# Six embedding fields looked up by matrix product instead of four, other blocks summed by rows, and the first half's layers spread over the second half

## The chip, the cores and the metric

The kernel runs on one core of a Trainium2 chip. The metric is the device time of one execution in microseconds; lower is better. Before the change three runs gave 242.49, 244.04 and 244.32 us (median 244.04).

## What is computed

For 512 samples, 32 embedding rows of 64 numbers are fetched, one from each of 32 tables (eight of the tables have 1000 rows, the others 1250 to 125000). Every one of the 496 pairs of fields gives one number through a 64x64 matrix of its own, and three dense layers follow:

```python
e = stack([tbl_f[ids[:, f]] for f in range(32)], axis=1)          # 512 x 32 x 64
pij = einsum('bpe,dpe,bpd->bp', e[:, rows], kernel, e[:, cols])   # 512 x 496 pairs
z = pij @ W.T + b                                                 # 512 x 256
h = relu(concat([z, dense_ctx], 1) @ W_top1 + b_top1)             # 272 -> 512
h = relu(h @ W_top2 + b_top2)                                     # 512 -> 256
y = h @ W_top3                                                    # 256 -> 1
```

Everything is float32.

## The kernel before

The batch is done in two halves of 256 samples (h = 0, 1). Two fields make a *couple*; there are 16 couples. `et` holds the embeddings transposed: 128 partitions are the two fields of a couple times 64, columns are samples.

**How embeddings arrive.** GpSimd fetches rows with indirect DMAs (L427), 128 rows of one field each, four to a couple and half, into `emb`; TensorE transposes a couple through PSUM (`transpose_couple`, L608, two matmuls) and ScalarE copies it to `et` (L448). In the first half two couples (fields 0, 1, 2, 5) come another way: their four tables are loaded whole, 125 partitions with 8 rows each (L388, L438); the ids are broadcast to 125 partitions (L434); VectorE compares the ids with the row numbers, one op for each of 8 blocks (L540), which makes one-hot tiles; and TensorE multiplies table blocks with them (`look_up`, L596), couple 0 first, then couple 1. ScalarE copies the result to `et` (L444).

**Steps.** A half has 64 steps. A step multiplies kernel weights with `et` (`contract`): four matmuls, which the trace records as eight passes (L643), or for a step *by rows* two matmuls, four passes (L636). The result lies in one of three PSUM slots of two banks, `T_SLOTS`. VectorE multiplies it with the other embedding (`multiply`: L523, by rows L513). Before a step, TensorE waits until the product three uses earlier has been taken from its slot. The products of steps not by rows are summed over partitions by TensorE (`sum_pairs`, L658), four steps at a time, 16 passes, into one PSUM bank, which ScalarE copies to `pij` (L469) after 32 steps. A product by rows has samples on partitions, and 16 sums of 64 numbers are taken along it: by ScalarE in four pieces of four ACTIVATEs with accumulation (L461), or by VectorE in one reduce (L529). Before, each half has 64 steps; 14 of the first half are by rows and 16 of the second, and the last two of these are VectorE's.

**Layers.** A half's pair sums are then transposed where they came by rows (`rows_out`, L619), multiplied with W (`z_early`, `z_late`, L667), and go through the layers `h1` (L705, L708), `h2` (L716) and `y` (L724). For the first half all of this is placed between steps of the second half (`MLP_AT`); for the second half it is the end of the program.

**What sets the order.** `make_plan` writes one list, `PLAN`, with every step, transposition (`couple`), sum, row reduction, and layer; each engine walks through this list in order and issues its own part, so a wait holds up all that stands behind it on the same engine. `ROW_BLOCKS`, `ROW_FROM` and `ROW_TO` say which steps go by rows and where they stand; pieces of ScalarE's row sums are due one to a step. `NEAR` and `COUPLE_LEAD` say how many steps ahead of its first use a couple is transposed: one step for couples below `NEAR` in the first half, else three, or directly behind sums of four steps that stand up to two steps earlier.

**Weights.** The 16 chunks of kernel weights (`kw`, 512 KB each, 128 partitions of 4 KB) are loaded by SyncE (L383) in both halves, into eight slots. Before, SyncE waits for all four tables before the first chunk; from chunk 2 on it waits for steps.

Of the kernel before, what the change touches and what calls it, by code (L numbers as in the profile page):

```python
# [32 lines left out]
FIELD_ORDER = (0, 1, 2, 5, 3, 4) + tuple(range(6, FIELDS))  # L33
LOOKED_UP = 2
LOOKUP_ROWS = 1000
LOOKUP_PARTS = 125
LOOKUP_BLOCKS = LOOKUP_ROWS // LOOKUP_PARTS

# [27 lines left out]
MLP_AT = (4, 8, 10, 13, 17)  # L66
NEAR = 8
# [3 lines left out]
def half_steps(h):  # L71
# [6 lines left out]
    for a in range(QUADS):  # L78
        for n in range(4 * a, 4 * a + 4):
            for b in range(a):  # L80
                if (n, b) in ROW_BLOCKS[h]:
                    by_rows += [("rows", n, 4 * b, at, bt) for bt in range(HBT)]
                else:
                    steps += [("pair", n, 4 * b + 2 * part, at + 2 * part, 0) for part in range(2)]
                at += 4
            if n % 4 >= 2:
                steps.append(("pair", n, 4 * a, at, 0))
                at += 2
        steps += [("singles", 4 * a + 3, 4 * a, at, 0), ("diags", 4 * a + 3, 4 * a, at + 2, 0)]
        at += 4  # L90
# [15 lines left out]
FILLS = 2  # L106
SUM_CHUNKS = 2 * FILLS
# [5 lines left out]
def chunks_of(h):  # L113

    rows = [(SUM_CHUNKS + c, min(P, ROWS[h] - c * P)) for c in range(-(-ROWS[h] // P))]
    return [(c, P) for c in range(SUM_CHUNKS - 2)] + rows + [(c, P) for c in range(SUM_CHUNKS - 2, SUM_CHUNKS)]
# [7 lines left out]
def by_dve(h, i):  # L124

    return h == HALVES - 1 and BY_ROWS[h].index(i) >= len(BY_ROWS[h]) - DVE_ROWS

# [71 lines left out]
ACT_ROWS = [row for row in ROW_PRODUCTS if not by_dve(*row)]  # L199
FULL_SUMS = [item for item in SUMS if fill_end(*item[1:])]  # L200
# [80 lines left out]
def build(nc, ids, ids_t, row_numbers, tables, k_chunks, w_t, b_pair, w1, w1_dense, b1, w2, b2, w3, dense_t, out):  # L281
    with ExitStack() as ctx:
# [3 lines left out]
        def sem(name):  # L286
# [6 lines left out]
        row_of = sb("row_of", [LOOKUP_PARTS, LOOKUP_BLOCKS])  # L293
# [24 lines left out]

        tbl = [emb[0:LOOKUP_PARTS, HBT + f // 2, f % 2 * LOOKUP_BLOCKS * D:(f % 2 + 1) * LOOKUP_BLOCKS * D]
               for f in range(2 * LOOKED_UP)]  # L320
        onehot = [prod[0:LOOKUP_PARTS, c, :, :] for c in range(LOOKUP_BLOCKS)]
        ids_all = pij[0:LOOKUP_PARTS, HALVES - 1, 0:2 * LOOKED_UP, :].bitcast(I32)

        ps = ctx.enter_context(nc.psum_tensor("ps", [P, 8, BATCH], F32))
        ACC, TP = 6, 7
        LOOKUP_BANK = (5, ACC)
# [14 lines left out]
        tables_loaded = [sem(f"tables_loaded{f}") for f in range(2 * LOOKED_UP)]  # L341
# [38 lines left out]
        def _(sp):  # L380
# [15 lines left out]

            for f in range(2 * LOOKED_UP):
                sp.wait_ge(tables_loaded[f], 16)
# [34 lines left out]
        def _(act):  # L433
            act.dma_start(ids_all, ids_t.unsqueeze(0).broadcast_to([LOOKUP_PARTS, 2 * LOOKED_UP, HB])  # L434
                          ).then_inc(lookup_ids_loaded, 16)
            act.dma_start(row_of[:, :], row_numbers).then_inc(row_of_loaded, 16)
            for f in (1, 3):
                act.dma_start(tbl[f], tables[FIELD_ORDER[f]].rearrange("(p c) d -> p (c d)", p=LOOKUP_PARTS)  # L438
                              ).then_inc(tables_loaded[f], 16)
            for item in PLAN:  # L440
# [55 lines left out]
        def _(dve):  # L496
            def wait_rows_taken(row):

                if by_dve(*row):
                    dve.wait_ge(dve_reduced, ROW_PRODUCTS.index(row) - len(ACT_ROWS) + 1)  # L500
# [38 lines left out]
            for c in range(LOOKUP_BLOCKS):  # L539
                nc.vector.tensor_scalar(onehot[c], ids_all.rearrange("p (j f) b -> p j (f b)", j=2),  # L540
# [32 lines left out]
        def _(pe):  # L573
# [16 lines left out]
            def look_up(m):  # L590
                for c in range(LOOKUP_BLOCKS):
                    pe.wait_ge(onehot_ready, c + 1)
                    for half in range(2):
                        f = 2 * m + half
                        pe.wait_ge(tables_loaded[f], 16)
                        mm = nc.tensor.matmul(ps[half * D:(half + 1) * D, LOOKUP_BANK[m], 0:HB],  # L596
                                              tbl[f][:, c * D:(c + 1) * D], onehot[c][:, m, half * HB:(half + 1) * HB],
                                              start=(c == 0), stop=(c == LOOKUP_BLOCKS - 1))
                mm.then_inc(looked_up, 1)
# [12 lines left out]
            def transpose_rows(h):  # L612
                pe.wait_ge(act_reduced, sum(row[0] <= h for row in ACT_ROWS))
                if h == HALVES - 1:
                    pe.wait_ge(dve_reduced, DVE_ROWS)
                pe.wait_ge(tp_taken, TP_USES.index(("rows_out", h)))
                for x, (c, rows) in enumerate(chunks_of(h)[SUM_CHUNKS - 2:-2]):
# [30 lines left out]
            def sum_pairs(h, start, end):  # L648
# [3 lines left out]
                if start % FILL_STEPS == 0 and (h or f):  # L652

                    pe.wait_ge(pij_ready, fill_taken(h, f - 1) if f else fill_taken(h - 1, FILLS - 1))
# [22 lines left out]
            for item in PLAN:  # L677
                kind, h = item[:2]
                if kind == "lookup":
                    look_up(item[2])  # L680
# [8 lines left out]
                elif kind == "z_early":  # L689
                    wait_slot("z_early", h)  # L690
                    pe.wait_ge(mlp_loaded, 16 * MLP_LOADS)
                    for f in range(FILLS - 1):
# [3 lines left out]
                elif kind == "z_late":  # L696
                    pe.wait_ge(prod_ready, (h + 1) * N_STEPS)
                    pe.wait_ge(pij_ready, fill_taken(h, FILLS - 1))
# [71 lines left out]
```

## Time and profile before

| | us |
|---|---|
| runs | 242.49, 244.04, 244.32 |
| the profiled execution: its own time | 242.65 |
| its span, first to last instruction | 240.7 |
| TensorE busy | 223.1 (93% of the span) |
| VectorE busy | 160.0 (66%) |
| ScalarE busy | 130.5 (54%) |
| GpSimd busy | 114.5 (48%) |

The page's strip of 40 equal slices shows how busy each engine is: TensorE 7, 1, 6, 8 tenths in the first four slices of 6 us and 8 or 9 after that to the end; VectorE 7 to 9 tenths in most of the steps; the granted clock is 9 or more tenths throughout. "Busy" is an average over stages with different limits: the first 24 us have limits of their own, and so has the last part. The chain of waits follows the end of the program back, at each step to what released it; a busy TensorE in it is work in its queue's order, and the pieces "issue", "ACT" and "DVE" in it are places where TensorE had nothing to do.

### The profile page before, as it was taken

What the parts mean: (1) busy time and instruction counts of PE and PEld (TensorE: products, weight loads), DVE (VectorE), ACT (ScalarE), POOL (GpSimd) and SP (SyncE); (2) the same over time, 40 slices, a digit from 0 to 9 for tenths busy, and PEclk for the clock granted to TensorE, in tenths of its full rate; (3) what the DMA queues carried; (4) which work ended last, traced back from release to release, by engine and by line L of the source; (5) the groups of instructions that cost most, each with busy time, mean ns of one, the idle gap of its engine ahead of it and who ended that gap; (6) DMA issues with size and microseconds to landing.
All of it is one profiled execution on the core that took longest, in us unless ns stands there. A gap on an engine that the chain in (4) does not pass through costs nothing.

```text
span 240.7 us, 4764 instructions
## 1 busy us (share of the span) xinstructions
PE 223.1 (93%) x1564; PEld 132.8 (55%) x1564; DVE 160.0 (66%) x148; ACT 130.5 (54%) x951; POOL 114.5 (48%) x126
## 2 busy tenths in 40 slices
PE   7168799999999999998999999999999999899896
PEld 7056656656455645564465485674456545554583
DVE  0350676667789778985976727355887789798020
ACT  2001100106794869894678537457796659896121
POOL 2777777777777777777777777600000000000000
PEclk9999999999999999999999999999999999999999
DMA  2635673143489725443525314320211220000000
GB/s 85 136 106 190 216 276 112 29 114 114 119 277 354 275 46 190 114 125 103 163 89 182 112 27 114 106 99 0 87 21 71 87 90 1 0 3 0 0 3 0
DMA packets 11205, 25.51 MB, mean 106 GB/s; under 512 B 3260, under 2 KB 3900, under 8 KB 11054
## 3 DMA queue, kind: packets, MB, share of 16 engines
q1 hardware_dynamic: 6822, 20.25, 24.5%
q0 software_dynamic: 3840, 3.94, 8.2%
q10 hardware_dynamic: 520, 1.03, 1.1%
q8 instruction: 13, 0.21, 0.3%
q14 instruction: 10, 0.08, 0.1%
HBM read 25.20 MB, written 0.00 MB: 105 GB/s over the span
## 4 chain that ended last, share of the span: by engine, by line
PE 87%; DMA 5%; issue 3%; DVE 1%; ACT 1%; ACTq 0%; DVEq 0%
PE ps L643 37%; PE ps L658 19%; PE ps L636 11%; DMA emb<-in_tbl 5%; PE ps L608 5%; PE ps L667 4%; PE ps L596 4%; PE ps L708 3%; PE ps L716 3%; DVE prod L523 1%; PE ps L724 1%; ACT et L448 1%; PE ps L705 1%; PE ps L619 0%; ACT pij L469 0%
## 5 line engine op out<-in xcount | busy, mean ns | idle before, releaser
L523 DVE TENSOR_TENSOR prod<-ps,et 128x1024 f32<-128x1024 f32 x98 | 115.6, 1218 | 46.5 <-PE ps L643 46.5
L427 POOL DMA_INDIRECT emb<-in_tbl,ids_sb x120 | 113.8, 948 | 39.8 <-issue 36.3
L461 ACT ACTIVATE row_prod<-row_prod 128x64 f32<-128x64 f32 x448 | 107.1, 243 | 0.4 <-DVE row_prod L513 0.4
L643 PE MATMUL ps<-et,kw 64*128 64x256 f32 x784 | 100.5, 388 | 4.6 <-issue 2.1
L643 PEld LDWEIGHTS ps<-et,kw 64*128 64x128 f32 x784 | 74.3, 186 | 34.3 <-issue 30.4
L461 ACT ACTIVATION_READ_ACCUMULATOR row_prod<-row_prod 128x1 f32 x448 | 84.8, 189 | 0.0
L658 PE MATMUL ps<-prod,sel 128*32 128x512 f32 x392 | 47.5, 599 | 0.0
L513 DVE TENSOR_TENSOR row_prod<-ps,emb 128x1024 f32<-128x1024 f32 x30 | 36.5, 1218 | 8.5 <-PE ps L636 8.5
L448 ACT ACTIVATE et<-ps 128x256 f32<-128x256 f32 x30 | 11.5, 382 | 51.7 <-PE ps L608 51.7
L636 PE MATMUL ps<-kw,et 64*128 64x512 f32 x120 | 32.1, 611 | 0.0
L658 PEld LDWEIGHTS ps<-prod,sel 128*32 128x32 f32 x392 | 10.1, 109 | 23.1 <-issue 16.9
L608 PEld LDWEIGHTS ps<-ident,emb 128*128 128x128 f32 x60 | 6.0, 140 | 20.5 <-issue 20.5
L596 PE MATMUL ps<-prod,emb 125*64 125x256 f32 x64 | 9.9, 449 | 6.8 <-DVE prod L540 4.9
L608 PE MATMUL ps<-ident,emb 128*128 128x128 f32 x60 | 13.0, 299 | 1.7 <-ACT et L448 1.1
L636 PEld LDWEIGHTS ps<-kw,et 64*128 64x128 f32 x120 | 10.4, 185 | 6.2 <-issue 5.2
L596 PEld LDWEIGHTS ps<-prod,emb 125*64 125x64 f32 x64 | 6.7, 164 | 9.7 <-issue 5.2
L540 DVE TENSOR_SCALAR prod<-pij,row_of 125x1024 f32<-125x1024 int32 x8 | 5.4, 747 | 9.0 <-DMA row_of<-in_row_numbers 9.0
L444 ACT ACTIVATE et<-ps 128x256 f32<-128x256 f32 x2 | 0.8, 384 | 18.5 <-PE ps L596 18.5
L667 PE MATMUL ps<-pij,w_sb 128*128 128x256 f32 (+1 forms) x40 | 9.4, 386 | 0.8 <-ACT pij L469 0.8
L667 PEld LDWEIGHTS ps<-pij,w_sb 128*128 128x128 f32 (+1 forms) x40 | 7.3, 189 | 4.2 <-issue 1.7
L469 ACT ACTIVATE pij<-ps 128x512 f32<-128x512 f32 x4 | 2.4, 597 | 11.3 <-PE ps L658 11.3
L708 PE MATMUL ps<-emb,w_sb 128*128 128x256 f32 x32 | 8.2, 382 | 0.0
(34 smaller groups left out, 53.9 us busy)
## 6 DMA issues: line engine op xcount, KB each, us to landing
kw<-in_k_chunks SPq DMA_DIRECT2D x32, 512.0 KB, 3.5
emb<-in_tbl,ids_sb POOLq DMA_INDIRECT x120, 2.5
w_sb<-in_w_t SPq DMA_DIRECT2D x1, 1280.0 KB
w_sb<-in_w SPq DMA_DIRECT2D x2, 512.0 KB
pij<-in_ids_t ACTq DMA_DIRECT2D x1, 500.0 KB
emb<-in_tbl SPq DMA_DIRECT2D x2, 250.0 KB
emb<-in_tbl ACTq DMA_DIRECT2D x2, 250.0 KB
w1d_raw<-in_w_dense SPq DMA_DIRECT2D x1, 256.0 KB
```

Source lines behind the costliest of these rows:

```text
L427: pool.indirect_dma_start(emb[:, bt, (2 * c + x) * D:(2 * c + x + 1) * D], None, tables[f], bass.IndirectOffsetOnAxis(ids_sb[:, f, bt:bt + ...
L448: nc.scalar.activation(et[:, item[2], cols(h)], ps[:, TP, 0:HB], ACT.Copy).then_inc(tp_taken, 1)
L461: last = nc.scalar.activation(pairs, pairs, ACT.Copy, accum_out=row_sums[:, h * HBT + STEPS[h][i][4], row:row + 1])
L513: nc.vector.tensor_tensor(row_prod[:, r % ROW_SLOTS, :, :], t, e, ALU.mult).then_inc(prod_ready, 1)
L523: nc.vector.tensor_tensor(prod[:, a % PROD_SLOTS, :, :].rearrange("p j (g b) -> p j g b", b=HB), t.rearrange("p j (g b) -> p j g b", b=HB) ...
L596: mm = nc.tensor.matmul(ps[half * D:(half + 1) * D, LOOKUP_BANK[m], 0:HB], tbl[f][:, c * D:(c + 1) * D], onehot[c][:, m, half * HB:(half + ...
L608: last = nc.tensor.transpose(ps[:, TP, b * P:(b + 1) * P], emb[:, h * HBT + b, 2 * c * D:2 * (c + 1) * D], ident[:, :])
L636: last = nc.tensor.matmul(t[:, jj, :], et[own, n, tile], kw[own, own_at * P:(own_at + 4) * P], start=True, stop=True)
L643: last = nc.tensor.matmul(t[:, jj, x * HB:(x + 1) * HB], kw[own, (own_at + x) * P:(own_at + x + 1) * P], et[own, right, cols(h)], start=Tr ...
L658: last = nc.tensor.matmul(ps[STRIP * (x % 4):STRIP * (x % 4 + 1), ACC, :], sel[:, STRIP - 2 - 2 * at:2 * STRIP - 2 - 2 * at], prod[:, PROD ...
L667: mm = nc.tensor.matmul(banks("z_early", h)[:, m, 0:HB], w_sb[0:rows, h, c, m * P:(m + 1) * P], pij[0:rows, h, c, :], start=(first and (c, ...
L708: mm = nc.tensor.matmul(to, w1_sb[:, kk, m * P:(m + 1) * P], z[:, kk, :], start=False, stop=(kk == ZM - 1))
```

## The change

Six fields (0, 1, 2, 5, 14, 18: three couples) are looked up by matrix product in the first half instead of four. The tables are packed on the host, two to a couple, padded with zeros from 1000 to 1024 rows, and lie on 128 partitions: three loads of 128 x 4 KB. The ids for couples 0 and 1 and the ids for couple 2 are two broadcast loads, and the tiny row numbers go ahead of them on ScalarE's queue. VectorE makes each block's one-hots in two ops, 1024 and 512 wide, and waits behind the first for the second load of ids. `look_up` goes block by block over all three couples. Couple 2 of the first half is neither fetched nor transposed. SyncE no longer waits for the tables before it loads chunks.

Both halves now have 16 steps by rows and 48 that are summed; two of the first half's and four of the second half's steps by rows are summed by VectorE. The layout of the weights in a chunk is such that blocks in a fourth couple can go by rows too. The layers of the first half start at steps 3, 6, 8, 37 and 48 (plus a shift of 8) of the second half instead of 4, 8, 10, 13 and 17 (plus 8). `NEAR` is 6 instead of 8.

```diff
-FIELD_ORDER = (0, 1, 2, 5, 3, 4) + tuple(range(6, FIELDS))
-LOOKED_UP = 2
-LOOKUP_ROWS = 1000
-LOOKUP_PARTS = 125
+LOOKED_UP_FIELDS = (0, 1, 2, 5, 14, 18)
+FIELD_ORDER = LOOKED_UP_FIELDS + tuple(f for f in range(FIELDS) if f not in LOOKED_UP_FIELDS)
+LOOKED_UP = len(LOOKED_UP_FIELDS) // 2
+LOOKUP_BLOCKS = 8
...
-ROW_BLOCKS = (((8, 1), (9, 1), (10, 1), (12, 1), (12, 2), (13, 1), (14, 1)),
-              ((6, 0), (7, 0), (8, 1), (9, 1), (10, 0), (11, 0), (12, 0), (13, 0)))
-ROW_FROM = (17, 8)
-ROW_TO = (45, 42)
+ROW_BLOCKS = (((8, 1), (9, 1), (10, 1), (11, 1), (12, 1), (13, 1), (15, 1), (15, 2)),
+              ((6, 0), (7, 0), (8, 1), (9, 0), (10, 0), (11, 1), (12, 0), (15, 1)))
+ROW_FROM = (16, 9)
+ROW_TO = (48, 38)
-DVE_ROWS = 2
+DVE_BLOCKS = (((15, 1),), ((6, 0), (12, 0)))
-MLP_AT = (4, 8, 10, 13, 17)
-NEAR = 8
+MLP_AT = (3, 6, 8, 37, 48)
+NEAR = 6
...
-            for f in (0, 2):
-                sp.dma_start(tbl[f], tables[FIELD_ORDER[f]].rearrange("(p c) d -> p (c d)", p=LOOKUP_PARTS)
-                             ).then_inc(tables_loaded[f], 16)
+            for c in (0, 2):
+                sp.dma_start(tbl[:, c], lookup_tables[c]).then_inc(tables_loaded[c], 16)
...
-            for f in range(2 * LOOKED_UP):
-                sp.wait_ge(tables_loaded[f], 16)
...
             act.dma_start(row_of[:, :], row_numbers).then_inc(row_of_loaded, 16)
-            for f in (1, 3):
-                act.dma_start(tbl[f], tables[FIELD_ORDER[f]].rearrange("(p c) d -> p (c d)", p=LOOKUP_PARTS)
-                              ).then_inc(tables_loaded[f], 16)
+            load_lookup_ids(0, 4, lookup_ids_loaded)
+            act.dma_start(tbl[:, 1], lookup_tables[1]).then_inc(tables_loaded[1], 16)
+            load_lookup_ids(4, 6, last_ids_loaded)
...
             for c in range(LOOKUP_BLOCKS):
-                nc.vector.tensor_scalar(onehot[c], ids_all.rearrange("p (j f) b -> p j (f b)", j=2),
+                nc.vector.tensor_scalar(prod[:, c, :, :], ids_all[:, 0:4, :].rearrange("p (j f) b -> p j (f b)", j=2),
+                                        row_of[:, c:c + 1], None, ALU.is_equal).then_inc(onehot_ready, 1)
+                if c == 0:
+                    dve.wait_ge(last_ids_loaded, 16)
+                nc.vector.tensor_scalar(onehot[c][2], ids_all[:, 4:6, :].rearrange("p f b -> p (f b)"),
                                         row_of[:, c:c + 1], None, ALU.is_equal).then_inc(onehot_ready, 1)
...
-            def look_up(m):
+            def look_up():
                 for c in range(LOOKUP_BLOCKS):
-                    pe.wait_ge(onehot_ready, c + 1)
-                    for half in range(2):
...
+                    for m in range(LOOKED_UP):
+                        pe.wait_ge(onehot_ready, 2 * c + (2 if m == 2 else 1))
+                        pe.wait_ge(tables_loaded[m], 16)
+                        for x in range(2):
...
+                        if c == LOOKUP_BLOCKS - 1:
+                            mm.then_inc(looked_up, 1)
```

Three places of the new order matter below. In these rows a matmul stands once, not as the two passes of the trace, and line numbers are those of the kernel the row belongs to.

TensorE from the end of the look-up to the fourth group of steps, first before, then changed. L608 and L620 are transpositions of a couple, L643 and L654 steps, L658 and L669 sums of four steps, L596 and L605 the look-up.

```order
L596 MATMUL ps<-prod,emb 64x256 x32
L608 MATMUL ps<-ident,emb 128x128 x2
L643 MATMUL ps<-et,kw 128x256 x4
L608 MATMUL ps<-ident,emb 128x128 x2
L643 MATMUL ps<-et,kw 128x256 x12
L608 MATMUL ps<-ident,emb 128x128 x2
L643 MATMUL ps<-et,kw 128x256 x8
L608 MATMUL ps<-ident,emb 128x128 x2
L643 MATMUL ps<-et,kw 128x256 x4
L658 MATMUL ps<-prod,sel 32x512 x8
L643 MATMUL ps<-et,kw 128x256 x4
L608 MATMUL ps<-ident,emb 128x128 x2
```

```order
L605 MATMUL ps<-row_prod,emb 64x256 x2
L654 MATMUL ps<-et,kw 128x256 x4
L620 MATMUL ps<-ident,emb 128x128 x2
L654 MATMUL ps<-et,kw 128x256 x12
L620 MATMUL ps<-ident,emb 128x128 x2
L654 MATMUL ps<-et,kw 128x256 x8
L620 MATMUL ps<-ident,emb 128x128 x4
L654 MATMUL ps<-et,kw 128x256 x4
L669 MATMUL ps<-prod,sel 32x512 x8
L620 MATMUL ps<-ident,emb 128x128 x2
L654 MATMUL ps<-et,kw 128x256 x16
```

The transposition of couple 2 ahead of the first step is gone; couples 5 and 6 are transposed back to back, and couple 7 stands directly behind the first sums, with four steps behind it that do not need it.

VectorE at the end of the first half and over the border, first before, then changed. L513 and L518 are products by rows, L523 and L528 other products, L534 row reductions, L554 and L563 the three pieces of the dense inputs' low parts.

```order
L513 TENSOR_TENSOR row_prod<-ps,emb 128x1024
L523 TENSOR_TENSOR prod<-ps,et 128x1024 x2
L554 TENSOR_TENSOR dense_x<-dense_raw,dense_x 64x512
L523 TENSOR_TENSOR prod<-ps,et 128x1024
L554 TENSOR_TENSOR dense_w<-w1d_raw,dense_w 32x512
L523 TENSOR_TENSOR prod<-ps,et 128x1024
L554 TENSOR_TENSOR dense_w<-w1d_raw,dense_w 32x512
L523 TENSOR_TENSOR prod<-ps,et 128x1024 x11
```

```order
L534 TENSOR_REDUCE row_sums<-row_prod 128x16
L518 TENSOR_TENSOR row_prod<-ps,emb 128x1024
L528 TENSOR_TENSOR prod<-ps,et 128x1024
L563 TENSOR_TENSOR dense_x<-dense_raw,dense_x 64x512
L534 TENSOR_REDUCE row_sums<-row_prod 128x16
L518 TENSOR_TENSOR row_prod<-ps,emb 128x1024
L563 TENSOR_TENSOR dense_w<-w1d_raw,dense_w 32x512
L528 TENSOR_TENSOR prod<-ps,et 128x1024
L563 TENSOR_TENSOR dense_w<-w1d_raw,dense_w 32x512
L518 TENSOR_TENSOR row_prod<-ps,emb 128x1024
L528 TENSOR_TENSOR prod<-ps,et 128x1024 x11
```

Two reductions now stand among the three dense pieces.

TensorE in the second half, steps 41 to 47 and the sums around them, changed order alone (before, `h2` and `y` stand at steps 21 and 25). L728 is `h2`, L736 is `y`, L647 steps by rows.

```order
L669 MATMUL ps<-prod,sel 32x512 x8
L654 MATMUL ps<-et,kw 128x256 x8
L647 MATMUL ps<-kw,et 128x512 x2
L654 MATMUL ps<-et,kw 128x256 x8
L728 MATMUL ps<-emb,w_sb 128x256 x8
L620 MATMUL ps<-ident,emb 128x128 x2
L647 MATMUL ps<-kw,et 128x512 x2
L654 MATMUL ps<-et,kw 128x256 x4
L669 MATMUL ps<-prod,sel 32x512 x8
```

The two VectorE reductions of this stretch stand behind the products of steps 44 and 47, one each side of `h2`.

## Rows read from the trace of the kernel before

**Rows 1.** The page: each engine's busy us, share of the span, instructions.
```profile
PE 223.1 (93%) x1564; PEld 132.8 (55%) x1564; DVE 160.0 (66%) x148; ACT 130.5 (54%) x951; POOL 114.5 (48%) x126
```

**Rows 2.** The chain of waits, the start: start us, us, what.
```profile
1.64 12.33 DMA emb<-in_tbl
14.01 8.79 PE ps L596 x62
...
24.33 1.14 PE ps L643 x8
```

**Rows 3.** The timeline, the start: start us, us, engine, line, op, names, [idle before].
```profile
10.18 0.94 POOL L427 DMA_INDIRECT emb<-in_tbl,ids_sb  x1 [0.30 <-issue]
10.19 5.42 DVE L540 TENSOR_SCALAR prod<-pij,row_of 125x1024 f32<-125x1024 int32 x8 [9.03 <-DMA row_of<-in_row_numbers]
...
11.43 1.02 POOL L427 DMA_INDIRECT emb<-in_tbl,ids_sb  x1 [0.30 <-issue]
```

**Rows 4.** Windows: stretch, us; busy of PE, PEld, DVE, ACT, POOL; clock, DMA share, GB/s.
```profile
3.00:4.00 1.00, 1.00 (x6) 1.00 (x6) 0.00 (x0) 0.94 (x1) 0.00 (x0) 1.00 0.32 124
18.00:19.00 1.00, 1.00 (x14) 0.80 (x12) 0.00 (x0) 0.00 (x0) 0.92 (x1) 1.00 1.02 397
```

**Rows 5.** Look-up passes: ns min/median/max, first and last start, in two overlapping stretches.
```profile
L596 PE MATMUL ps<-prod,emb x18: 380/634/689, 14.0 to 17.5; 125*64 125x256 f32 x18
...
L596 PE MATMUL ps<-prod,emb x48: 379/379/554, 17.1 to 22.4; 125*64 125x256 f32 x48
```

**Rows 6.** The page's DMA issues: KB each, us to landing.
```profile
kw<-in_k_chunks SPq DMA_DIRECT2D x32, 512.0 KB, 3.5
```

**Rows 7.** The chain of waits, first and last of five waits behind a transposition.
```profile
29.62 0.52 issue
...
43.05 0.52 issue
```

**Rows 8.** The chain of waits, sums and steps of the first half.
```profile
60.71 1.85 PE ps L658 x16
62.56 0.37 PE ps L608 x2
...
68.81 1.85 PE ps L658 x16
...
76.60 1.85 PE ps L658 x16
...
78.82 1.06 PE ps L643 x8
...
80.75 0.86 PE ps L643 x8
```

**Rows 9.** The chain of waits, sums around the border of the halves.
```profile
100.59 1.85 PE ps L658 x16
...
122.22 1.00 PE ps L658 x8
```

**Rows 10.** Groups by line: busy us, mean ns of one, idle before.
```profile
L523 DVE TENSOR_TENSOR prod<-ps,et 128x1024 f32<-128x1024 f32 x98 | 115.6, 1218 | 46.5 <-PE ps L643 46.5
...
L529 DVE TENSOR_REDUCE row_sums<-row_prod 128x16 f32<-128x1024 f32 x2 | 2.4, 1210 | 0.0
...
L554 DVE TENSOR_TENSOR dense_w<-w1d_raw,dense_w 32x512 fp32r<-32x512 f32 x2 | 1.4, 684 | 0.1
```

**Rows 11.** Windows of the second half's steps, in two parts; columns as above.
```profile
123.22:172.06 48.84, 48.84 (x324) 29.95 (x328) 29.32 (x26) 31.94 (x225) 24.23 (x26) 1.00 0.29 84
172.06:221.87 49.81, 48.69 (x365) 26.46 (x366) 42.78 (x38) 39.63 (x320) 0.00 (x0) 1.00 0.13 44
```

**Rows 12.** The chain of waits, second half: layer h2, and sums around VectorE's reductions.
```profile
158.38 3.65 PE ps L716 x16
...
202.95 1.85 PE ps L658 x16
...
212.18 1.85 PE ps L658 x16
```

More of the change, by code:

```diff
@@ L85, in half_steps @@
                 at += 4
-            if n % 4 >= 2:
+            if n % 4 == 2:
                 steps.append(("pair", n, 4 * a, at, 0))
-                at += 2
+                at += 4
+                own_four = at - 2
+            elif n % 4 == 3:
+                steps.append(("pair", n, 4 * a, own_four, 0))
         steps += [("singles", 4 * a + 3, 4 * a, at, 0), ("diags", 4 * a + 3, 4 * a, at + 2, 0)]
@@ L105 @@
 BY_ROWS = [[i for i, s in enumerate(steps) if s[0] == "rows"] for steps in STEPS]
-FILLS = 2
-SUM_CHUNKS = 2 * FILLS
+FILLS = [-(-len(summed) // FILL_STEPS) for summed in SUMMED]
+SUM_CHUNKS = 2 * max(FILLS)
 ROWS = [16 * len(blocks) for blocks in ROW_BLOCKS]
@@ L115, in chunks_of @@
     rows = [(SUM_CHUNKS + c, min(P, ROWS[h] - c * P)) for c in range(-(-ROWS[h] // P))]
-    return [(c, P) for c in range(SUM_CHUNKS - 2)] + rows + [(c, P) for c in range(SUM_CHUNKS - 2, SUM_CHUNKS)]
+    early = 2 * FILLS[h] - 2
+    return [(c, P) for c in range(early)] + rows + [(c, P) for c in range(early, early + 2)]
 def row_place(h, i):
@@ L124, in by_dve @@
 def by_dve(h, i):
-    return h == HALVES - 1 and BY_ROWS[h].index(i) >= len(BY_ROWS[h]) - DVE_ROWS
+    return (STEPS[h][i][1], STEPS[h][i][2] // 4) in DVE_BLOCKS[h]
 def first_steps(h):
@@ L199 @@
 ACT_ROWS = [row for row in ROW_PRODUCTS if not by_dve(*row)]
+DVE_ROWS = [row for row in ROW_PRODUCTS if by_dve(*row)]
 FULL_SUMS = [item for item in SUMS if fill_end(*item[1:])]
@@ L278, in slot_pairs, with build @@
     return rows
-def build(nc, ids, ids_t, row_numbers, tables, k_chunks, w_t, b_pair, w1, w1_dense, b1, w2, b2, w3, dense_t, out):
+def build(nc, ids, ids_t, row_numbers, lookup_tables, tables, k_chunks, w_t, b_pair, w1, w1_dense, b1, w2, b2, w3, dense_t, out):
     with ExitStack() as ctx:
@@ L450, in _ @@
                     act.wait_ge(transposed, TP_USES.index(item) + 1 - LOOKED_UP)
-                    for x, (c, rows) in enumerate(chunks_of(h)[SUM_CHUNKS - 2:-2]):
+                    for x, (c, rows) in enumerate(chunks_of(h)[2 * FILLS[h] - 2:-2]):
                         last = nc.scalar.activation(pij[0:rows, h, c, :], ps[0:rows, TP, x * HB:(x + 1) * HB], ACT.Copy)
@@ L499, in wait_rows_taken @@
                 if by_dve(*row):
-                    dve.wait_ge(dve_reduced, ROW_PRODUCTS.index(row) - len(ACT_ROWS) + 1)
+                    dve.wait_ge(dve_reduced, DVE_ROWS.index(row) + 1)
                 else:
@@ L613, in transpose_rows @@
                 pe.wait_ge(act_reduced, sum(row[0] <= h for row in ACT_ROWS))
-                if h == HALVES - 1:
-                    pe.wait_ge(dve_reduced, DVE_ROWS)
+                pe.wait_ge(dve_reduced, sum(row[0] <= h for row in DVE_ROWS))
                 pe.wait_ge(tp_taken, TP_USES.index(("rows_out", h)))
-                for x, (c, rows) in enumerate(chunks_of(h)[SUM_CHUNKS - 2:-2]):
+                for x, (c, rows) in enumerate(chunks_of(h)[2 * FILLS[h] - 2:-2]):
                     for b in range(HBT):
@@ L691, in _ @@
                     pe.wait_ge(mlp_loaded, 16 * MLP_LOADS)
-                    for f in range(FILLS - 1):
+                    for f in range(FILLS[h] - 1):
                         pe.wait_ge(pij_ready, fill_taken(h, f))
```

44 lines of the change are left out of this document (24 added, 20 removed).

## The prediction

> **What bounds the kernel now.** I read the page's head first: TensorE is busy for 223.1 us, 93% of the span [rows 1]. Then the chain of waits. From 24.33 us on it is TensorE's own queue almost without a break, so there a change pays by what it takes out of that queue or out of its waits. Ahead of that stands a start with other limits: 12.33 us for the table loads, 8.79 us for the look-up's 62 passes, then copies and a transposition until the first step at 24.33 [rows 2]. The profiled execution took 242.65 us, at the lower end of the three runs (242.49 to 244.32, median 244.04).
>
> **The start: transfers.** The loads of tables and ids on 125 partitions keep 0.32 of the 16 DMA engines busy and move 124 GB/s; chunks, 128 partitions of 4 KB, fill 1.02 and 397 GB/s [rows 4]. The new table loads have exactly the chunks' form. What decides now is the second load of ids, last on ScalarE's queue: VectorE waits for it behind its first op, so all later one-hots do. Ahead of it and with it that queue carries 4 + 512 + 512 + 256 KB; SyncE's queue has more than that to carry, so if the two share evenly, 2.6 MB pass first. At 397 GB/s this is 6.6 us. The first bytes of before flow at about 1.6 us, where the chain's DMA piece begins [rows 2]; GpSimd's fetches take a tenth. A chunk of 1.3 us of data lands 3.5 us after issue [rows 6], so a lag of a half to one us belongs on top. I take 9.5 us; ends are 8 and 11.5.
>
> **The start: look-up.** Eight one-hot ops 1024 wide took 5.42 us, 0.68 each [rows 3]; half as wide I take 0.4, so a block now costs VectorE 1.1 us. TensorE has 12 passes a block. Before, 48 passes ran from 17.1 to 22.4 us, 0.11 each; the first 16 or so, from 14.0 to 17.1, took 0.19 to 0.2 each, with a median matmul of 634 ns against 379 [rows 5]: the lower of TensorE's two levels (1.2 and 2.4 GHz), after a start in which it mostly waited, though the granted clock reads 1.00 there too [rows 4]. At the upper level a block costs 1.3 us, so TensorE, not VectorE, sets the pace. From the ids' landing at 9.5: third one-hot 0.4, first of the next block 0.7, that is 10.6; then 84 passes at 0.11 are 9.2 us, and 1.4 for 3.1 us at the lower level, which I assume again since TensorE waits for most of the time before: 21.2. One copy and its wait follow, 0.5 as in [rows 7], then the first step at 21.7; the transposition of couple 2 with its copy is gone. Against 24.33: **-2.6**. At the upper level it is -4.0; with ids at 11.5, -0.6.
>
> **GpSimd's fetches** for the first half are four fewer, so each couple is fetched 5 us earlier than its number was; couple 7 is the tight one. Its last fetch is number 20. The sixth is issued at 11.43 and each takes 1.02 and 0.30 of issue [rows 3], so number 20 is issued by 29.9 and lands by 32.4, or 1 us sooner since ids arrive sooner. TensorE comes to couple 7 behind seven steps, sums, four transpositions, three waits and five returns, 11.9 us after the first step begins [rows 7, 8], at 33.6: no wait, with little to spare. What a fetch costs while VectorE makes one-hots is in the same rows: 0.94 us just before they begin, 1.02 at 11.43, 0.08 more. The Trainium skill, SBUF - State Buffer, section "SBUF: two separate sides", says that a VectorE op in a two-port mode and GpSimd's descriptor writing lock each other out wholly. By the row the new ops delay the fetches by about 0.5 us and the sum stays; by the rule it could be most of their 8.8 us, which is a rival below.
>
> **The first half's queue.** (a) Five times TensorE waited 0.52 us behind a transposition for the copy that the next step needed [rows 7]; with couples 6 and 7 moved ahead three such waits remain: **-1.0**. (b) One group of sums of two steps, 1.00 us [rows 9], is gone, as 48 instead of 50 products are summed; two steps by rows cost TensorE what they cost before, 0.86 a step: **-1.0**. (c) A cycle of six steps and their sums takes 8.1 us with a transposition directly behind the sums, 7.8 with it in the middle (60.71 to 68.81, 68.81 to 76.60) [rows 8]. One more is now behind sums: **+0.3**.
>
> **The border of the halves.** VectorE gets two reductions of 1.21 us among three dense pieces of 0.69 [rows 10]. I walked both queues from the sums behind step 54 to the end of those at step 2 of the second half: a step 0.86 on TensorE, 0.2 more on coming back from sums or a transposition [rows 8], sums 1.85, a product 1.17 on VectorE (1.22, less overlap) and TensorE at most three slots ahead. VectorE then has 12 products, two reductions and three pieces, 18.5 us, on top of two products in hand, and TensorE waits for it at the first three steps of the second half; the end comes after 21.4 us. The stretch of before, 100.59 to the end of 122.22's sums, is 22.6 us [rows 9]; without its two-step sums and one more step, 20.8. So **+0.5**, with ends 0 and +2.4 (both reductions on the path). ScalarE's pieces for the first half's last rows must be done before `rows_out`; I put nothing on that.
>
> **The second half.** In its first part (123 to 172 us) the layers fill TensorE without a gap while VectorE is busy for 29.3 of 48.8 us; in the second VectorE is busy for 42.8 of 49.8 [rows 11]. Moving `h2` (3.65 [rows 12]) and the shorter `y` from one to the other adds no TensorE work. Count the second part as 35 steps at 0.86, 7 sums at 1.85, 4 transpositions at 0.37 and nine returns to steps at 0.2 [rows 8]: 46.3 us of work in 49.8, 3.5 of waits. The cycle from 202.95 to 212.18 takes 9.2 instead of 8.1 [rows 8, 12], where VectorE's two reductions stood. They now stand beside `h2` (3.65 us of TensorE alone, which covers the first wholly, and the second all but 0.4); the two others stand beside `z_early` and `h1`, 8 us of TensorE, and cost nothing as long as that cover is there. The pure stretch of steps 48 to 55 has no wait: 1.4 us a step for TensorE with sums, 1.17 for VectorE. I count 1.3 us of waits left there, and 1.0 new in the first part, whose last two cycles lose the layers: **-1.2**. The end, from step 63 on, keeps its order: the last row pieces are due before `rows_out`.
>
> **Sum:** -2.6 - 1.0 - 1.0 + 0.3 + 0.5 - 1.2 = -5.0, so 237.6 against the profiled 242.65. Since the runs lie up to 1.7 above that execution, I set the median half a microsecond up, at **238.2 us**.
>
> **Rivals.**
> 1. *The start gains more and the waits of VectorE vanish:* clock at the upper level through the look-up (-1.4 more), ids at 8 us (-1.5), nothing lost at the border (-0.5): 235 or a little under. For it: TensorE already gets the passes of couple 0 soon after its warm-up matmuls. Against: 634 ns before [rows 5]. Chance 0.23.
> 2. *VectorE takes over.* If its four reductions of the two dense places are all paid (2.4 at the border instead of 0.5, 2.4 beside `h2` instead of 0.4), 242.1: no change that can be told. For it: 42.8 of 49.8 us busy [rows 11], and the cycle of 9.2. Against: `h2` covers. Chance 0.12.
> 3. *Fetches locked out.* With GpSimd held for the 8.8 us of one-hots, as the rule quoted above would have it, couple 7 lands about 38 to 41 and TensorE waits 5 to 8 us at it, early, where nothing is ahead to hide it: 243 to 246. Against: 0.08 a fetch [rows 3]. Chance 0.04.
> 4. *The wide loads do not go wide.* If the broadcast ids or the packed tables move at 124 GB/s as before [rows 4], 2.6 MB take 21 us, the first step comes at 35 and the time is near 251: slower. It decides from the ids' landing: past 14.5 us nothing is won, past 17 it is over 1% slower. Against: the chunks' row. For it: no broadcast on 128 partitions is in this trace. Chance 0.06.
> The forecast itself, 236 to 240.8, has 0.55.
>
> **Range and chances.** 234.5 to 242.2 takes in the forecast with the bounds of its start, rival 1 and most of rival 2. A measurement here tells about 1% from no change, 2.4 us. Faster by over 1% (under 241.6): 0.55 + 0.23 + a little of rival 2, 0.81. Within 1%: most of rival 2 and 3, 0.13. Slower: rival 4, 0.06.
>
> **What would show it.** First step near 21.7 and look-up passes at 0.11; DMA share near 1 from 2 to 10 us; the one-hots starting near 5, pausing until about 9.5; no idle time of TensorE ahead of couple 7; in the border a wait of TensorE for VectorE of 1 to 2 us; no cycle of 9 us in the second half. A first step past 24, or a TensorE that waits for VectorE in every cycle, would make the prediction wrong.

## The result and the profile after

The changed kernel takes 241.31 us (median of 6 runs, 241.17 to 241.68) against 243.27 (242.49 to 244.32) for the kernel before on the same chip: ratio 0.9912, interval 0.9891 to 0.9933. It is faster by 0.9%, where I forecast 238.2 us and 2.1%. The profiled execution took 241.45 us, its span went from 240.7 to 239.4.

The page's first two parts; each strip has 40 slices of 6 us. The first line answers to [rows 1].

```profile
PE 224.8 (94%) x1578; PEld 131.9 (55%) x1578; DVE 167.5 (70%) x160; ACT 123.3 (52%) x887; POOL 113.9 (48%) x122
...
PE   6379889999999999999799999999999999999896
...
PEclk9659999999999999999999999999999999999999
```

TensorE's sum hardly moved (223.1 to 224.8 us); VectorE has 7.5 us more to do and ScalarE 7.2 less. The strips point to the start: TensorE has 3 tenths in the second slice, and the granted clock is 6 and 5 tenths in the second and third. The chain of waits there (start us, us, what) answers to [rows 2]:

```profile
2.12 10.66 DMA pij<-in_ids_t
...
12.81 0.52 DVE row_prod L549
...
13.37 12.18 PE ps L605 x88
...
26.10 1.13 PE ps L654 x8
```

The chain enters by the **last ids**. They land at 12.78 us; the forecast was 9.5. TensorE's passes start at 13.37, and the first step comes at 26.10, 1.8 us later than before (24.33) instead of 2.6 earlier.

Windows of the start (stretch, us; busy of PE, PEld, DVE, ACT, POOL; clock, DMA share, GB/s), and then the loads' times from issue to landing, which answer to [rows 4, 6]:

```profile
3.00:4.00 1.00, 1.00 (x6) 1.00 (x6) 0.00 (x0) 0.89 (x1) 0.84 (x1) 1.00 1.12 193
4.00:5.00 1.00, 1.00 (x8) 1.00 (x7) 0.00 (x0) 0.00 (x0) 0.70 (x2) 1.00 0.76 238
...
9.00:10.00 1.00, 0.74 (x4) 0.00 (x0) 0.00 (x0) 0.00 (x0) 0.69 (x2) 0.50 1.03 404
```

```profile
emb<-in_lookup_tables SPq DMA_DIRECT2D x2, 512.0 KB, 8.0
kw<-in_k_chunks SPq DMA_DIRECT2D x2, 512.0 KB, 11.0
...
pij<-in_ids_t ACTq DMA_DIRECT2D x1, 256.0 KB, 10.7
```

The loads do go wide: share near 1, 385 to 414 GB/s from 7 to 12 us. But from 2 to 5 us they move only 138, 193 and 238 GB/s, at shares of 0.76 to 1.12: the engines are occupied and bring little. By the windows' sum 3.5 MB have passed when the last ids land, not the 2.6 MB I had put ahead of them: two chunks (1 MB) on SyncE's queue are nearly through as well. So SyncE's queue has moved about 2 MB by then, against 1.3 MB on ScalarE's. The clock column shows 0.50, the lower level, in the windows from 9 to 18 us.

The look-up's passes in two stretches (ns min/median/max, first and last start) answer to [rows 5]:

```profile
L605 PE MATMUL ps<-prod,emb x16: 491/634/634, 14.3 to 18.1; 128*64 128x256 f32 x16
...
L605 PE MATMUL ps<-prod,emb x44: 379/379/634, 17.7 to 24.7; 128*64 128x256 f32 x44
```

They take 634 ns until 18 us and 379 after, as before, but for some 4.5 us instead of 3.

Behind the first step the kernel gains 3.1 us, where I forecast 2.4. From the first step to the end of the sums at step 2 of the second half it takes 97.81 us (26.10 to 123.91) against 98.89 (24.33 to 123.22); from there to the end 115.5 against 117.5. Three views follow: the chain around the border and around `h2`, which answers to [rows 9, 12]; from the timeline, TensorE's one recorded wait for VectorE in the border (in brackets the idle time before, and who ended it); and, from the kernel before, TensorE's waits from 123 to 222 us (us in total, times, longest).

```profile
102.46 1.85 PE ps L669 x16
...
106.57 1.21 DVE row_prod L518
...
118.12 1.24 DVE row_prod L518
...
122.06 1.85 PE ps L669 x16
...
184.18 1.85 PE ps L669 x16
...
190.78 3.65 PE ps L728 x16
...
196.57 1.85 PE ps L669 x16
```

```profile
119.50 1.13 PE L654 MATMUL ps<-et,kw 64*128 64x256 f32 x8 [0.84 <-DVE row_prod L518]
```

```profile
PE ps L643 <- DVE prod L523: 1.1, 1, 1.1
```

In the border the chain runs over VectorE from 106.57 to 119.36 us, so VectorE sets the pace there, although TensorE is recorded as idle for it only once. From 123 to 222 us no idle time of TensorE is recorded at all; before there was one such wait, for a product of VectorE.

So -1.3 us of span is +1.8 at the start, -1.1 in the first half with the border, and -2.0 in the second half. The question is the start.

### The profile page after: what moved, and what is told of

Same layout as the page of the kernel before. It is cut to its first block, busy times and chain, and to the rows that moved or that the text cites. A ratio compares the mean times of both kernels' runs of the same rounds, so it can differ in the third digit from the quotient of the medians.

```text
span 239.4 us, 4741 instructions
## 1 busy us (share of the span) xinstructions
PE 224.8 (94%) x1578; PEld 131.9 (55%) x1578; DVE 167.5 (70%) x160; ACT 123.3 (52%) x887; POOL 113.9 (48%) x122
## 4 chain that ended last, share of the span: by engine, by line
PE 86%; DMA 4%; DVE 4%; issue 3%; ACT 1%; ACTq 1%; DVEq 0%
PE ps L654 37%; PE ps L669 18%; PE ps L647 11%; PE ps L605 5%; DMA pij<-in_ids_t 4%; PE ps L678 4%; PE ps L620 4%; PE ps L720 3%; PE ps L728 3%; DVE row_prod L518 2%; PE ps L736 1%; DVE prod L528 1%; PE ps L717 1%; DVE row_sums L534 1%; ACT et L453 0%
## 5 line engine op out<-in xcount | busy, mean ns | idle before, releaser
L528 DVE TENSOR_TENSOR prod<-ps,et 128x1024 f32<-128x1024 f32 x96 | 113.4, 1216 | 36.4 <-PE ps L654 36.4
L466 ACT ACTIVATE row_prod<-row_prod 128x64 f32<-128x64 f32 x416 | 99.5, 243 | 5.5 <-DVE row_prod L518 5.4
L654 PE MATMUL ps<-et,kw 64*128 64x256 f32 x768 | 98.5, 388 | 2.6 <-DVE row_prod L518 0.8
L654 PEld LDWEIGHTS ps<-et,kw 64*128 64x128 f32 x768 | 71.8, 186 | 36.5 <-issue 31.7
L466 ACT ACTIVATION_READ_ACCUMULATOR row_prod<-row_prod 128x1 f32 x416 | 78.7, 189 | 0.0
L669 PE MATMUL ps<-prod,sel 128*32 128x512 f32 x384 | 46.8, 599 | 0.0
L518 DVE TENSOR_TENSOR row_prod<-ps,emb 128x1024 f32<-128x1024 f32 x32 | 38.9, 1215 | 8.0 <-PE ps L647 7.9
L647 PE MATMUL ps<-kw,et 64*128 64x512 f32 x128 | 34.1, 609 | 0.0
L669 PEld LDWEIGHTS ps<-prod,sel 128*32 128x32 f32 x384 | 10.2, 109 | 22.4 <-issue 16.1
L620 PEld LDWEIGHTS ps<-ident,emb 128*128 128x128 f32 x58 | 6.0, 140 | 18.5 <-issue 18.3
L605 PE MATMUL ps<-prod,emb 128*64 128x256 f32 x64 | 11.1, 473 | 4.0 <-DVE prod L545 3.1
L620 PE MATMUL ps<-ident,emb 128*128 128x128 f32 x58 | 12.5, 297 | 1.7 <-ACT et L453 1.7
L647 PEld LDWEIGHTS ps<-kw,et 64*128 64x128 f32 x128 | 11.3, 186 | 4.5 <-issue 3.6
L449 ACT ACTIVATE et<-ps 128x256 f32<-128x256 f32 x3 | 1.1, 383 | 20.9 <-PE ps L605 20.8
L545 DVE TENSOR_SCALAR prod<-pij,row_of 128x1024 f32<-128x1024 int32 x8 | 6.1, 758 | 6.5 <-DMA pij<-in_ids_t 6.5
L678 PE MATMUL ps<-pij,w_sb 128*128 128x256 f32 x40 | 9.4, 386 | 0.8 <-ACT pij L474 0.8
L605 PEld LDWEIGHTS ps<-prod,emb 128*64 128x64 f32 x64 | 5.3, 167 | 8.1 <-issue 5.9
L678 PEld LDWEIGHTS ps<-pij,w_sb 128*128 128x128 f32 x40 | 7.4, 190 | 3.7 <-issue 2.0
L489 ACT ACTIVATE emb<-ps,b_sb 128x256 f32<-128x256 f32 x6 | 2.8, 473 | 10.2 <-PE ps L720 10.2
```

The source lines that it names most:

```text
L466: last = nc.scalar.activation(pairs, pairs, ACT.Copy, accum_out=row_sums[:, h * HBT + STEPS[h][i][4], row:row + 1])
L518: nc.vector.tensor_tensor(row_prod[:, r % ROW_SLOTS, :, :], t, e, ALU.mult).then_inc(prod_ready, 1)
L528: nc.vector.tensor_tensor(prod[:, a % PROD_SLOTS, :, :].rearrange("p j (g b) -> p j g b", b=HB), t.rearrange("p j (g b) -> p j g b", b=HB) ...
L605: mm = nc.tensor.matmul(ps[x * D:(x + 1) * D, LOOKUP_BANK[m], 0:HB], tbl[:, m, x * LOOKUP_BLOCKS * D + c * D: x * LOOKUP_BLOCKS * D + (c + ...
L620: last = nc.tensor.transpose(ps[:, TP, b * P:(b + 1) * P], emb[:, h * HBT + b, 2 * c * D:2 * (c + 1) * D], ident[:, :])
L647: last = nc.tensor.matmul(t[:, jj, :], et[own, n, tile], kw[own, own_at * P:(own_at + 4) * P], start=True, stop=True)
```

## The experiments

All ratios are to the kernel before, run on the same chip (243.3 to 243.6 us in the three batches). The changed kernel stands at 0.9912.

**Chunks behind the start's loads.** SyncE waits before its first chunk.

```diff
+            sp.wait_ge(last_ids_loaded, 16)
+            for c in range(LOOKED_UP):
+                sp.wait_ge(tables_loaded[c], 16)
             for k in range(HALVES * CHUNKS):
```

> The changed kernel, but SyncE waits for the three packed tables and for both id loads before it loads the first chunk. Theory A (the two early chunk loads, 1 MB, take DMA time ahead of the last ids): the last ids land 2 to 2.6 us sooner than 12.8, near 10.4, the first step comes near 23.7 instead of 26.1, and the time falls by about 2.4 us to 238.9. Rival B (the last place on ScalarE's queue or the broadcast itself makes the last ids late, not the chunks): they land within 0.7 us of 12.8 and the time stays within 0.7 us of 241.3.

Measured 238.91 us, ratio 0.9824 (0.9801 to 0.9846). Its chain of waits at the start:

```profile
2.12 8.69 DMA pij<-in_ids_t
...
11.37 11.07 PE ps L608 x88
...
22.99 1.14 PE ps L657 x8
```

The last ids land at 10.81 instead of 12.78. So two chunks on the other queue cost them 2.0 us: the even share of two queues, on which I built 9.5, did not happen. The Trainium skill, DMA: Bandwidth & Descriptors, section "Issuing engines are not separate DMA queues", says that DMAs of all issuing engines run on the same 16 DMA engines and interleave; this run agrees (8.69 us to landing instead of 10.66). The profiled execution's first step gained 3.1 us, as its passes also came to the upper level earlier: they took 631 ns until 13 us and 379 from 14 on, where in the changed kernel that came at 18. The median time gained 2.4 us, near the 2.0 of the landing.

**Order within ScalarE's queue.** The same, with the last ids ahead of the middle table.

```diff
-            act.dma_start(tbl[:, 1], lookup_tables[1]).then_inc(tables_loaded[1], 16)
             load_lookup_ids(4, 6, last_ids_loaded)
+            act.dma_start(tbl[:, 1], lookup_tables[1]).then_inc(tables_loaded[1], 16)
```

> The kernel whose chunks wait for the start's loads (238.9), with the last ids ahead of the middle table on ScalarE's queue. If the landing is set by all bytes ahead in a queue, the last ids land about 2 us sooner (near 8.8) and the table takes their place at 10.8. TensorE needs that table at the second pass of block 0, so its passes still start at about 10.9: first step near 22.9 and 238.9, no change. Rival: a table issued later is not slower than the last ids were, lands by 9.5 and the first step comes at 21.9: near 237.9.

239.18 us, ratio 0.9809 (0.9769 to 0.9849): no change against the run above. The table takes the ids' place at the end of the chain, at 11.30 us. Who is last in the queue makes no difference where both are needed; the bytes do. The ids themselves came 1 us sooner, not 2. The two profiled executions can't be compared by their first steps, 24.27 and 22.99: here the passes stayed at the lower level until past 15 us, and 92 of them took 12.28.

**Reading one row 128 times.** The ids are given as 128 equal rows in memory, loaded row by row.

```diff
-                act.dma_start(ids_all[:, lo:hi, :], ids_t[lo:hi].unsqueeze(0).broadcast_to([P, hi - lo, HB])
+                act.dma_start(ids_all[:, lo:hi, :], ids_t[:, lo:hi, :]
```

> The changed kernel, with the ids of the looked-up fields given as 128 equal rows in memory and loaded row by row, instead of one row broadcast to 128 partitions; bytes, queues and order are the same. Theory: part of what my start missed is that the first microseconds move little (138 to 238 GB/s from 2 to 5 us in the profile after, where I reckoned 397). If reading one row 128 times is the reason, 2 to 5 us now move some 350 GB/s, the last ids land about 1 us sooner (11.8 instead of 12.8), the first step comes near 25.1, and the time is near 240.3. Rival: the first microseconds are slow whatever is read (the queues are just starting, with GpSimd's fetches of short rows among them): GB/s as before, the last ids near 12.8, 241.3.

240.37 us, ratio 0.9858 (0.9822 to 0.9893); the first expectation, to a tenth, though the interval just meets that of the changed kernel, so the trace has to show the cause. Windows of the start (columns as above), the chain, and ScalarE's queue in the first 16 us (packets, MB, their time as a share of 16 engines), in the changed kernel and in this run:

```profile
3.00:4.00 1.00, 1.00 (x6) 1.00 (x6) 0.00 (x0) 0.89 (x1) 0.92 (x1) 1.00 0.79 287
4.00:5.00 1.00, 1.00 (x10) 1.00 (x9) 0.00 (x0) 0.00 (x0) 0.70 (x2) 1.00 1.02 406
```

```profile
2.12 9.41 DMA pij<-in_ids_t
...
12.19 12.62 PE ps L605 x88
...
25.35 1.13 PE ps L654 x8
```

```profile
q10 hardware_dynamic: 576, 1.32, 30.1%
q10 hardware_dynamic: 576, 1.32, 22.3%
```

The broadcast made 3 to 5 us slow: 287 and 406 GB/s instead of 193 and 238, and the last ids at 11.53 instead of 12.78. The packets are as many and carry as much in both kernels; with one source row read for 128 partitions they take longer. From 2 to 3 us both kernels move little (138 and 172 GB/s), so most of that is not the broadcast's. The first step gains only 0.75 us of the 1.25, as the passes take longer here (12.62 us for 12.18).

**TensorE kept at work.** `WARM_UPS` is the number of matmuls that TensorE does at the start on data that nobody reads; 10 became 50, then 40.

> The changed kernel with 50 warm-up matmuls instead of 10, so that TensorE works until about 12 us. Theory C (the look-up is long because TensorE fell to its lower level while it waited from 5.5 to 13.4 us): the granted clock stays up, 96 passes at 0.11 us take 10.4 us from about 13, the first step comes near 24.3 and the time falls by about 1.7 us to 239.6. Rival D (one-hots or tables set the pace of the look-up, the clock does not): first step within 0.5 us of 26.1, time within 0.5 us of 241.3.

241.47 us, ratio 0.9924 (0.9900 to 0.9949): no gain, because the warm-ups themselves ended last, at 14.85 us, 1.5 us after the changed kernel's passes begin (13.37).

> The changed kernel with 40 warm-up matmuls instead of 10. With 50 they ended at 14.85 us, 1.5 us after the third one-hot was there; by their rate of 0.117 us a pass 40 end at 12.5, just ahead of the one-hots that wait for the last ids. Theory C (the lower level makes the look-up 2 us longer than it need be): look-up passes 0.11 us apart from 13.4 on, first step near 24.3, time near 239.6. Rival D (the clock was hidden behind one-hots and ids): first step and time within 0.5 us of 26.1 and 241.3.

239.61 us, ratio 0.9841 (0.9811 to 0.9872), the time expected. The chain of the run with 40:

```profile
1.52 11.96 PE ps L686 x80
13.48 10.53 PE ps L605 x96
...
24.56 1.14 PE ps L654 x8
```

Warm-ups now end at 13.48 us, where the changed kernel's passes begin (13.37), the passes take 379 ns almost from the first, and the 12.18 us of 88 passes become 10.53 of 96. So the lower level costs the changed kernel 1.5 to 1.7 us, all of it in the look-up. I had put 1.4 on it.

**One-hots in another order.** All eight wide one-hots before VectorE waits for the last ids, the narrow ones behind; TensorE looks up couples 0 and 1 first.

```diff
+            dve.wait_ge(last_ids_loaded, 16)
+            for c in range(LOOKUP_BLOCKS):
-                if c == 0:
-                    dve.wait_ge(last_ids_loaded, 16)
                 nc.vector.tensor_scalar(onehot[c][2], ...
```

> The changed kernel, but VectorE makes all eight wide one-hots (couples 0 and 1) before it waits for the last ids and makes the eight narrow ones, and TensorE looks up couples 0 and 1 first. If the wait for the last ids behind the first wide op is what delays the look-up: 64 passes start near 10.7 when the third load (table 1) lands, the first step comes near 24.2 and the time falls by 1.9 us to 239.4. If the tables or the clock set the pace all the same: first step 25.5 or later. GpSimd's fetches: if alternating wide and narrow ops hold it off, fetches beside the wide ops take 1.0 us and only those beside narrow ones 1.8; if ops on 128 partitions hold it off, all take 1.8.

238.28 us, ratio 0.9783 (0.9754 to 0.9813). With the tables' landing instead of the last ids' as the start's limit, its first step comes at 23.84. It also shows what the order does to GpSimd. Its timeline of VectorE (eight wide ops, eight narrow ones) and GpSimd, and behind it GpSimd's in the changed kernel, where wide and narrow ops alternate with a period of 1.06 us:

```profile
7.32 5.40 DVE L545 TENSOR_SCALAR prod<-pij,row_of 128x1024 f32<-128x1024 int32 x8 [6.15 <-DMA pij<-in_ids_t]
...
9.86 1.01 POOL L430 DMA_INDIRECT emb<-in_tbl,ids_sb  x1 [0.31 <-issue]
...
12.64 3.24 DVE L549 TENSOR_SCALAR row_prod<-pij,row_of 128x512 f32<-128x512 int32 x8
...
13.93 1.28 POOL L430 DMA_INDIRECT emb<-in_tbl,ids_sb  x1 [0.30 <-issue]
```

```profile
13.37 1.77 POOL L430 DMA_INDIRECT emb<-in_tbl,ids_sb  x1 [0.30 <-issue]
15.45 1.81 POOL L430 DMA_INDIRECT emb<-in_tbl,ids_sb  x1 [0.30 <-issue]
```

A fetch costs 1.01 to 1.06 us beside most of a run of wide ops, 1.12 to 1.28 beside narrow ones, mostly 1.81 beside alternating ones. It is the alternation, not the 128 partitions; why alternating ops hold it so, no run shows. Three other runs show that it can be worse: with 40 warm-ups, with the ids as 128 rows and with no VectorE sums in the first half, one fetch beside the alternating ops took 4.32, 3.27 and 5.38 us, and ended 0.1 us behind VectorE's last one-hot.

**The old start with the rest of the change.** The kernel before with the new row blocks, the new places of the layers and `NEAR` 6; two couples looked up, one by one, behind tables on 125 partitions.

```diff
-MLP_AT = (4, 8, 10, 13, 17)
-NEAR = 8
+MLP_AT = (3, 6, 8, 37, 48)
+NEAR = 6
```

> The start of the kernel before (two couples looked up, tables and ids on 125 partitions, SyncE waits for tables, couple 2 fetched and transposed) with all the rest of the change. Theory (the new start costs 1.8 us and the rest gains about 3.1): first step at 24.3 as before, and the time near 240.2, 1.1 us under the changed kernel. Rival (the rest gains only because the start is later and everything it needs has arrived): the time stays at 241 to 242.

243.11 us (10 runs), ratio 0.9983 (0.9953 to 1.0014): nothing gained in all, where I expected the rest of the change to show alone. Its chain after the first step, which comes at 25.31 us, 1.0 later than in the kernel before:

```profile
29.45 5.59 DMA emb<-in_tbl,ids_sb
...
36.73 3.35 PE ps L664 x16
...
44.11 1.85 PE ps L664 x16
```

A fetch whose DMA takes 5.59 us beside the chunks holds the transposition of couple 6 for 1.6 us, and the sums that follow run at the lower level (3.35 us instead of 1.85, clock 0.54 from 37 to 40 us). From the second sums on (44.11) to the end it takes 197.2 us, as the changed kernel does from 42.20; the kernel before takes 199.9 from its second sums (40.83). So the rest of the change does gain 2.7 us there, and 3.3 are lost ahead of it: 1.0 by the first step, the others by the late fetch and the lower level. With `NEAR` 6 couple 6 is wanted earlier, and without the third couple looked up GpSimd has four more fetches ahead of it; no run has `NEAR` 8 here, so the share of that one setting stays open.

**No VectorE sums in the first half.** ScalarE sums those two steps too.

```diff
-DVE_BLOCKS = (((15, 1),), ((6, 0), (12, 0)))
+DVE_BLOCKS = ((), ((6, 0), (12, 0)))
```

> The changed kernel with the first half's two reductions at the border of the halves given to ScalarE (VectorE keeps the four of the second half). My sum put 0.5 us on the border and counted VectorE's 2.4 us there as mostly covered; the trace shows a chain over VectorE from 106 to 119 us. If VectorE sets the border: the stretch from the sums behind step 54 to the end of those at step 2 of the second half shrinks from 21.45 us by 0.7 to 1.5 and the time falls by as much, to about 240.2. If ScalarE then holds up the transposed row sums of the first half (eight more pieces, 7.7 us, before rows_out), TensorE waits there instead and the time stays or grows by up to 3 us.

242.20 us, ratio 0.9935 (0.9893 to 0.9977), no measurable change. Its chain of waits:

```profile
102.58 1.85 PE ps L669 x16
...
120.90 1.85 PE ps L669 x16
...
186.60 0.03 DVE prod L528
...
198.14 2.26 PE ps L654 x16
...
203.69 3.65 PE ps L728 x16
```

The border takes 20.2 us (102.58 to 122.75) instead of 21.45, so the two reductions cost 1.3 of their 2.4 us there. The gain is given back: ScalarE is done later, `rows_out` stands at 146.53 instead of 134.31 and the planner puts the layers behind it, `h2` at 203.69 instead of 190.78. The second half's reductions then lie on the chain (186.60 to 198.14, over VectorE) instead of beside `h2`.

**The start's parts together.** Wide one-hots first with 28 warm-ups; then, with that order and 20 warm-ups, also all three tables on SyncE and the chunks behind tables and ids; last, this with the ids as 128 rows.

> The kernel with the eight wide one-hots first (238.3 us) and 28 warm-up matmuls, which end near 9.7 us, just before table 1 lands at 10.1. If the clock is what is left: 64 passes at 0.11 from 10.2 to 17.2, 32 more to 20.6, first step near 21.2 and time near 235.6. If GpSimd's fetches become the bound once the first step is this early: TensorE waits 1 to 3 us at the transposition of couple 6 or 7 and the time stays at 236.5 to 238.

236.67 us, ratio 0.9722 (0.9691 to 0.9753), the first step at 21.30.

> As with wide one-hots first, and SyncE loads all three tables and waits for tables and ids before the first chunk, 20 warm-up matmuls. Table 1 should land near 8 instead of 10.1, so the look-up starts near 8 and the first step comes near 19.5. If only the start limits: 233.8 us. If fetches limit (number 20 is issued at 28.2 and landed 5.6 us after issue where chunk loads ran beside it, so by 31 to 34, and couple 7 is wanted 11.9 us after the first step, at 31.4): a wait of up to 2.5 us there, and a time of 235 to 236.5, no better than the run without the earlier tables.

235.78 us, ratio 0.9693 (0.9661 to 0.9726): 5.5 us under the changed kernel, which is the whole of its earlier first step:

```profile
1.68 7.99 DMA emb<-in_lookup_tables
...
9.81 10.16 PE ps L607 x92
...
20.52 1.14 PE ps L656 x8
```

By its time I had expected fetches to limit it. The trace shows otherwise: couples 6 and 7 are transposed at 29.27 and 32.53 with no wait for a fetch; a table's landing still sets the start.

> As the run with everything at the start (wide one-hots first, all three tables on SyncE, chunks behind them, 20 warm-ups: 235.8), with the ids as 128 equal rows in memory. If the broadcast slows the start, table and ids land about 0.8 us sooner (8.9 instead of 9.7) and the time is near 235.0; if not, 235.8.

235.52 us, ratio 0.9669 (0.9630 to 0.9709), the same within the intervals, although the first step comes another 1.2 us earlier, at 19.36. TensorE's waits in the timeline and the chain show why:

```profile
28.79 0.44 PE L622 MATMUL ps<-ident,emb 128*128 128x128 f32 x2 [1.25 <-DMA emb<-in_tbl,ids_sb]
32.72 0.44 PE L622 MATMUL ps<-ident,emb 128*128 128x128 f32 x2 [0.58 <-DMA emb<-in_tbl,ids_sb]
```

```profile
27.03 0.94 POOL emb L433
...
28.28 4.40 DMA emb<-in_tbl,ids_sb
```

Here the chain runs over GpSimd's queue from the first fetch on, so the fetches now set the time. A start that is earlier still should gain nothing more unless they come sooner; no run has tried it.

## Why the prediction was wrong

**The start: transfers** is the step that failed: last ids at 9.5 us, measured 12.78, outside my ends of 8 and 11.5. Two assumptions did it. I let ScalarE's and SyncE's queues share evenly, so that the chunks would stay behind; they cost 2.0 us (the run with chunks held back). And I took 397 GB/s from the first byte, with a lag of a half to one us, from chunks that read distinct rows; the stretches with the broadcast moved 193 and 238, and 1.25 us of landing hang on it (the run with plain ids). Each was measured alone; together they make 3.2 of the 3.3 us, but no run takes both away in this order of loads. Under the fourth rival I said that the trace shows no broadcast on 128 partitions, but there I priced only 124 GB/s for the whole 2.6 MB.

**The start: look-up** was right in kind and too short. From the ids' landing to the second block's first pass it took 1.5 us (12.78 to 14.28) instead of 1.1. One block costs VectorE 1.06 us (forecast 1.1), 84 passes behind the first block took 11.3 us (14.28 to 25.55) instead of 10.6: the lower level lasted some 1.5 us longer than I assumed. Why is not shown; with plain ids the passes began 1.2 us sooner and yet took longer. The rows that I named for a granted clock of 1.00 beside passes of 634 ns are of other stretches; the row that shows it stands at the end. Copy and wait 0.55. Together: first step 26.10 for 21.7, a miss of 4.4 us in a sum whose total missed by 3.7 (-1.3 of span for -5.0).

**GpSimd's fetches** were mis-sized: I put 0.5 us on the one-hots, and four fetches of 1.77, 1.81, 1.81 and 1.45 instead of 0.94 make 3.1. Couple 7 did not wait; it was transposed directly behind its sums at 38.18, with a start 4.4 us later than forecast. The third rival's time did not come, but its mechanism did in part: in three runs one fetch was held until VectorE's last one-hot, up to 5.38 us, though TensorE did not wait at couple 7 there either. The rule behind it (the Trainium skill, SBUF - State Buffer, section "SBUF: two separate sides") has a VectorE op in a two-port mode keep GpSimd out for that whole instruction. The trace agrees in part: fetches are held, but one op's 0.47 or 0.74 us does not give the times, and beside 5.40 us of wide ops back to back fetches take only 1.01 to 1.24 us.

**The first half's queue and the border** came out near the sum: -1.1 for -1.2 from the first step to the sums behind the border, the border 21.45 for 21.4, with one recorded wait of 0.84 for VectorE where I forecast 1 to 2. Part of that is luck. The +0.5 stood against 20.8 us without reductions; the run without them takes 20.2, so they cost 1.3, and the rest was shorter than I reckoned. What I did not see is that couple 6 hangs on the third couple looked up: with the old start its fetch comes too late, and what the rest of the change gains behind the second sums is lost ahead of them.

**The second half** gave -2.0 for -1.2. I had counted 3.5 us of waits in the kernel before and 2.3 left; recorded from 123 to 222 us are 1.1 before and none now. So the one wait explains 1.1 of the 2.0 us, and no run separates the other 0.9. `h2` covers the reductions beside it, as the run without border sums shows from the other side: there they stand ahead of `h2`, and the chain goes over them.

The second rival (VectorE takes over) fell: VectorE sets the pace in the border alone, at 1.3 us, and not beside `h2`. The fourth fell too, as the loads use all the engines, though the broadcast did bring less than I reckoned. The first rival's time, 235, is nearly what the kernel reaches once the start is mended (235.5); two of its conditions, the upper level and early ids, were the right ones to ask for, and the change brought neither.

## What to carry over

When several loads at a start are waited for together, add the bytes of every queue that is issued by then, later loads for later stages included, and let those wait behind. Price a broadcast read of memory by a row that shows one, or store the copies. An earlier start is worth only what the next resource in line (here GpSimd's fetches) allows, so follow it too.

## What the hardware showed

- With the ids as a broadcast load (one row read for 128 partitions) beside the table loads, the DMA engines were busy at shares of 1.12 and 0.76 and moved 193 and 238 GB/s in two windows; with the same ids as 128 rows in memory, 0.79 and 1.02, 287 and 406 GB/s.
- An indirect fetch issued beside alternating 1024- and 512-wide VectorE ops takes mostly 1.81 us, two op pairs of 1.06 less its issue of 0.30, and in three runs one took 3.27 to 5.38, until the ops ended; beside back-to-back ops of one width 1.01 to 1.28.
- In the changed kernel the granted clock fell to 0.50 between 8 and 9 us, with TensorE mostly idle since 5.5, and rose between 18 and 19, with passes since 13.4. Before, passes of 634 ns [rows 5] stand under a granted clock of 1.00, as in the window of that kernel below, and in the run with chunks held back passes of 631 ns do until 13 us. So the pass length tells the level more surely than that column.

```profile
15.00:16.00 1.00, 1.00 (x8) 0.76 (x6) 0.61 (x1) 0.00 (x0) 0.69 (x2) 1.00 0.34 94
```
